# Values' matmuls of two attention steps run together on every odd step

## The edit

On an odd step TensorE now runs the values' matmuls of step `s - 3` and then those of step `s - 2`; on an even step it runs none. Everything else is the same: the waits, the counts, the buffers and the other engines' programs.

```diff
-                    gp = lambda j: PAIR * j + s - 2
-                    if live(gp, layer.steps):
-                        sp_ = (s - 2) % PAIR
+                    for late in (3, 2) if s % 2 else ():
+                        gp = lambda j: PAIR * j + s - late
+                        if not live(gp, layer.steps):
+                            continue
+                        sp_ = (s - late) % PAIR
                         f, pp, kt = sp_ // 8 % 2, sp_ // 4 % 2, sp_ % 4
                         if sp_ % UNIT == 0 and some(gp, 1):
```

## The computation

```python
# layer 0                                   (layer 1: one softmax)
attn1 = softmax(einsum('bhqd,bhkd->bhqk', q1, k1) * SCALE)
attn2 = softmax(einsum('bhqd,bhkd->bhqk', q2, k2) * SCALE)
x = einsum('bhqk,bhkd->bhqd', attn1 - lambda_full * attn2, v1)
```

## The kernel as it stood

| | |
|---|---|
| time, median of 3 runs | 1193.82 us |
| span of the profiled execution | 1191.8 us |
| TensorE matmul busy | 1024.8 us (86%) |
| VectorE busy | 786.2 us (66%) |
| ScalarE busy | 616.9 us (52%) |
| GpSimd busy | 433.8 us (36%) |
| attention of layer 0, roughly | 50 to 510 us of the span |
| attention of layer 1, roughly | 745 to 985 us of the span |

### Its profile

One profiled execution on the slowest core, in us unless ns is written; L12 is line 12 of the kernel. 1 busy time (PEld: TensorE's weight loads), 2 busy tenths in 40 slices (PEclk: granted clock), 3 DMA queues, 4 the chain that ended last, 5 costly groups with the idle time before them and its releaser, 6 DMA issues.

```text
span 1191.8 us, 26260 instructions
## 1 busy us (share of the span) xinstructions
PE 1024.8 (86%) x7545; PEld 537.8 (45%) x7546; DVE 786.2 (66%) x2056; ACT 616.9 (52%) x897; POOL 433.8 (36%) x769
## 2 busy tenths in 40 slices
PE   3799999999999999974999945999999995399993
PEld 1244444444444444452666622444444543166662
DVE  4878878888888888535443437778888865444434
ACT  1177776767676766761333321577666673133331
POOL 5253544343434342331222222334355434122221
PEclk9799999999999999996999975899999997699997
DMA  3365452323333333110111133334444400111114
GB/s 88 60 170 130 97 134 49 89 48 86 49 85 49 85 49 77 52 46 23 41 36 38 36 91 58 57 55 82 88 103 95 95 12 21 28 37 38 38 39 117
DMA packets 82664, 79.53 MB, mean 67 GB/s; under 512 B 10553, under 2 KB 74561, under 8 KB 82593
## 3 DMA queue, kind: packets, MB, share of 16 engines
q1 hardware_dynamic: 71184, 45.48, 19.9%
q0 software_dynamic: 11408, 33.15, 9.6%
HBM read 28.09 MB, written 21.60 MB: 42 GB/s over the span
## 4 chain that ended last, share of the span: by engine, by line
PE 70%; DVE 10%; issue 6%; ACT 3%; DMA 3%; POOL 3%; SPq 2%; POOLq 1%; DVEq 0%; ACTq 0%
PE ps L755 15%; PE ps L724 15%; PE ps L738 13%; PE ps L1391 12%; DVE row_max L943 4%; PE ps L1413 4%; PE ps L1402 3%; PE ps L648 2%; ACT s_act L1356 2%; DMA stack<-max_rows 1%; DVE xn L1008 1%; POOLq L1569 1%; PE ps L657 1%; PE ps L654 1%; SPq L1298 1%
## 5 line engine op out<-in xcount | busy, mean ns | idle before, releaser
L943 DVE TENSOR_REDUCE row_max<-ps 128x1 f32<-128x512 f32 x768 | 501.2, 684 | 125.1 <-PE ps L738 120.6
L780 ACT ACTIVATE probs<-ps 128x1024 f32<-128x1024 f32 x384 | 393.1, 1024 | 184.3 <-PE ps L724 182.7
L738 PE MATMUL ps<-stack 96*128 96x512 bf16 x768 | 258.9, 403 | 43.4 <-DVE row_max L943 26.4
L755 PE MATMUL ps<-probs,vpad 128*32 128x256 f32 x3072 | 249.1, 393 | 0.4 <-ACT outT L773 0.3
L724 PE MATMUL ps<-stack 128*128 128x256 bf16 x1536 | 238.1, 278 | 3.4 <-DMA stack<-max_rows 3.4
L724 PEld LDWEIGHTS ps<-stack 128*128 128x128 bf16 x1536 | 120.5, 98 | 173.1 <-issue 119.8
L1391 PE MATMUL ps<-w_exp,s_rowsT 128*128 x312 | 156.5, 625 | 15.2 <-ACT s_rowsT L1344 10.5
L1327 POOL DMA_INDIRECT results<-s_out,s_place x78 | 74.7, 957 | 231.1 <-DVE s_dest L1549 135.7
L738 PEld LDWEIGHTS ps<-stack 96*128 96x128 bf16 x768 | 75.8, 99 | 130.4 <-DVE row_max L943 102.2
L1350 ACT COPY s_hidT<-ps 128x512 f32<-128x512 f32 x78 | 45.6, 585 | 171.0 <-PE ps L1402 171.0
L1537 DVE COPY s_out<-ps 128x128 f32<-128x128 f32 x78 | 22.7, 291 | 137.7 <-PE ps L1413 137.7
(11 more groups left out here) (200 smaller groups left out, 1009.4 us busy)
## 6 DMA issues: line engine op xcount, KB each, us to landing
stack<-parts SPq DMA_DIRECT2D x192, 64.0 KB
rows_in<-zero_rows POOLq DMA_DIRECT2D x21, 520.0 KB, 5.4
w_exp<-in_L_ffn_w_dram POOLq DMA_DIRECT2D x40, 256.0 KB, 4.6
stack<-parts SPq DMA_DIRECT2D x96, 96.0 KB
stack<-parts SPq DMA_DIRECT2D x192, 32.0 KB
s_rows<-rows_in SPq DMA_DIRECT2D x78, 65.0 KB, 1.8
ctx_sb<-in_ctx_dram SPq DMA_DIRECT2D x16, 256.0 KB, 3.1
w_exp<-results SPq DMA_DIRECT2D x32, 128.0 KB, 2.8
```

The source lines that it names most:

```text
L738: nc.tensor.matmul(maxs[t], stack[0:MROW, slot, s % 8, NK + t * P:NK + (t + 1) * P], stack[0:MROW, slot, s % 8, 0:NK], start=True, stop=Tr ...
L755: ins = nc.tensor.matmul(oacc[32 * i:32 * i + 32, f, :], vpad[:, f, pp, kt, i, :], probs[:, sp_ % 4, i, :], start=(sp_ % UNIT == 0), stop= ...
L780: nc.scalar.activation(probs[:, s % 4], score[s % 2], ACT.Exp, scale=SCALE).then_inc(z["exp_done"], 1)
L943: nc.vector.tensor_reduce(row_max[:, c2, t, s % 8:s % 8 + 1], maxs[t], axis=AX.X, op=ALU.max, negate=True).then_inc(z["mx_taken"], 1)
```

## A guess before measuring

TensorE was taken to bound the attention loop, with VectorE nearly even. A loss of 86 us over 192 pairs, less 25 us for hidden side jobs, plus 7 us for VectorE's small operations, gave 1262 us, range 1225 to 1290.

## Timing with the edit

Run time went up by 3.4%.

The changed kernel takes 1233.34 us (median of 4 runs, 1233.07 to 1234.61), against 1193.89 us for the kernel before on the same chip: the ratio is 1.0335, with a 95% interval of 1.0321 to 1.035. It is slower by 39.5 us. The forecast was 1262 us with a range of 1225 to 1290.

A forecast was written before the change was run, and what follows sets the result against it.

The forecast's parts named there:

- Second maxima's load must wait until 1.76 us; +0.45 us per pair: Odd step's second maxima matmul waits for VectorE's even-step reduction; a pair takes 3.55 us against 3.10, 86 us for 192.
- Sixteen values' matmuls take about 1.00 us: Odd step on TensorE: sixteen value matmuls and the way back to the scores, about 1.00 us against 0.57 for eight.
- The saved switch is 0.14 us: TensorE's switch of operand shape around the values' matmuls, paid once per pair instead of twice: some 0.14 us.
- rival case: Reductions don't hold the odd step's maxima, only saved switches count: 192 x 0.14 = 27 us, 1167 us; chance of faster 0.06.
- 192 pairs: Attention loop's 384 steps counted as 192 pairs, each charged +0.45 us: 86 us.
- Side jobs in even steps give back 25 us: Even steps' wait of about 0.6 us hides side jobs there, though most lie in odd steps: some 25 us back.
- VectorE's small operations cost 7 us more: VectorE's small operations of the routing, in even steps, delay the gate: +7 us.
- 86 - 25 + 7 = 68 us: Predicted total loss: pairs' waits 86 us, less 25 for hidden side jobs, plus 7 for VectorE's small routing operations.

## Afterwards

### Why the range held and the size was overestimated

**The main cause of the outcome.** TensorE's second maxima matmul of a step may only start when VectorE has reduced the same buffer for the step before, 1.76 us after that step's first maxima matmul. With the values' matmuls between any two steps' maxima that distance came about by itself; without them in even steps TensorE stands waiting, and then runs sixteen values' matmuls while VectorE has nothing to reduce. A pair of steps without side jobs grows from 3.10 to 3.53 us. With one group of values' matmuls put back between the two maxima, and the other behind them, the kernel took 1192.98 us, 0.9993 of the kernel before: all 39.5 us of the loss are gone.

**"Second maxima's load must wait until 1.76 us; +0.45 us per pair": right.** The trace has exactly 1.76 us (268.93 to 270.69 us), and 108 of 191 pairs grew by 0.43 us within 0.035, together 46.6 us.

**"Sixteen values' matmuls take about 1.00 us": right.** They take 1.00 us from their start to the next scores' (262.97 to 263.97 us).

**"The saved switch is 0.14 us": too small.** Only the way back to the scores was counted, not the way in. Where no reduction holds TensorE, a pair gets shorter by 0.24 to 0.25 us: most of the last pairs of each layer, which have no maxima, go from 2.67 to 2.43 us and the like. This didn't enter the sum, as the wait hid the way in, but it makes the rival case (a saving only) 192 x 0.24 = 46 us instead of 27. The Trainium skill says, in "TensorEngine Tiling (Array Packing)", section "Key Properties", that changing the tiling mode drains TensorE. The trace agrees in that a change of tile costs time: from maxima to scores, both over all 128 columns of the array, it is 0.43 us, from maxima to values, on 32 columns each, 0.53. That 0.10 on the way in and the 0.14 on the way back make the 0.24.

**"192 pairs": the first miss.** The maxima are those of the unit that follows, so the last unit of each layer has none, and no wait. Its 15 pairs got faster by 3.5 us together. At 0.43 us each they had been booked as a loss of 6.5 us; that is 10 us of the overestimate.

**"Side jobs in even steps give back 25 us": right in kind, too large in size.** 35 pairs with a transpose or routing job on the even step grew by 3.4 us in all instead of 15.1: 12 us given back.

**"VectorE's small operations cost 7 us more": the wrong sign, the second miss.** Around a unit's steps 4 to 7 and 10 to 11, VectorE's other work was already making TensorE wait before the change: with maxima over half the keys, the kernel before took 0.27, 0.27 and 0.64 us less on these pairs in layer 0 and 2.80 us less on the longest pairs in layer 1, and only 0.01 us less on a plain one. Time that is already waited for VectorE can't be lost again, and the sixteen values' matmuls give VectorE a stretch in which to catch up: TensorE's wait ahead of the first maxima matmul of step 6 in layer 0 went from 0.58 to 0.15 us. The 26 pairs there that did not grow by 0.43 us got faster by 5.5 us in all, where 11.2 us of loss were booked: 17 us.

So the sum of 86 - 25 + 7 = 68 us should have been 82.1 (191 pairs at 0.43) - 10 - 12 - 17 - 1 (the other seven pairs, and rounding) = 42 us; from the scores of layer 0's first step to those of layer 1's last pair the trace has grown by 42.3. The pairs were put into these groups by the starts in the trace, in part by how much they grew, so the groups are a reading of the outcome and no test of it. That the pairs of steps 4 to 11 waited for VectorE is shown by the halved reductions and by the waits in the trace; it is not settled how much each of its operations does. Cutting the normalisation of the query rows to 8 of 128 columns made both kernels faster by 6 to 8 us (1187.73 and 1226.98 us), most of it on the longest pairs of layer 1, and left the distance at 39.3 us.

**A check of the mechanism from the other side.** With maxima over half the keys the changed order took 1144.67 us, the order before 1163.07: as soon as the reductions are short, the saved switches win and the change is worth 18.4 us.

### What to carry to other kernels

When two engines hand single buffers back and forth, the work that lies between two hand-overs is what hides the other engine's time: before work is moved together to save switches, lay the consumer's duration (here two reductions of 0.65 us, and 0.42 us until they start) beside what is left between two producers. An average balance is not enough: VectorE was busy 83% on average in the middle of the first attention and had room in every plain step, yet the uneven spacing cost 14% of a plain pair. Then count the places where the cost can't arise (the last rounds of a software pipeline, places that already wait for that engine) before multiplying by the number of rounds.

### What the runs showed of the hardware

- Two reductions of 128x512 float32 from PSUM in a row take 1.29 us and two of 128x256 take 0.76: half the columns save 41% of the time, not 50%. Four of 128x512 in a row take 2.48 us.
- A VectorE operation on 16 columns (the sum of two arrays in SBUF) took 0.16 us in one kernel and 1.17 us in another, where it met a GpSimd operation of 1.21 us. The Trainium skill, "SBUF — State Buffer", section "SBUF: two separate sides", has GpSimd and some operations of VectorE, those with two SBUF inputs among them, take a shared pair of ports as an exclusive lock for a whole instruction; the trace agrees, as VectorE's operation started 0.08 us behind GpSimd's and ended within 0.1 us of it. The reductions, which read PSUM, kept to 656 to 693 ns each in all 768 of the kernel before.
